# Expert weights split into 128-column tensors with one offset, and offsets loaded at TensorE's waits

## The edit

Each 128-column chunk of the expert weights becomes a tensor of its own, so that all chunks of an expert lie at the same offset, which the registers hold; it was an offset per expert to which each chunk added its own. The host's layout of the weights and the loads and splits of them follow. The offsets of phases 0 and 1 are loaded before the first transpose of sorted rows, those of phase 2 between state products, those of phase 3 where they were. Some semaphore waits of TensorE are left out or stand earlier.

```diff
-        eng.dma_start(t["wd0"][:, :], io["wd0"]).then_inc(self.s_down, 16)
+        for c in range(NC):
+            eng.dma_start(t["wd0"][c][:, :], io["wd0"][:, E * P * c:E * P * c + E * P]).then_inc(self.s_down, 16)
...
-        w1h = sb("w1h", [P, (E + 1) * FF], F16)
-        w1l = sb("w1l", [P, (E + 1) * FF], F16)
-        wd1 = sb("wd1", [P, (E + 1) * FF], F32)
+        w1h = [sb(f"w1h{c}", [P, (E + 1) * P], F16) for c in range(NC)]
+        w1l = [sb(f"w1l{c}", [P, (E + 1) * P], F16) for c in range(NC)]
+        wd1 = [sb(f"wd1{c}", [P, (E + 1) * P], F32) for c in range(NC)]
...
-            def load_offsets(u):
-
-                ph, j = sorted_tile(u)
-                if j % CHUNK == 0:
-                    eng.wait_ge(s_weight_offsets, ph + 1)
-                    js = chunk_tiles(j // CHUNK)
+            def load_offsets(ph, chunks=range(CHUNKS)):
+
+                eng.wait_ge(s_weight_offsets, ph + 1)
+                for c in chunks:
                     _, values = nc.values_load_multi_w_load_instructions(
-                        at_w[0:1, ph % 2, js], engines=[mybir.EngineType.PE], min_val=0, max_val=(E - 1) * FF,
+                        at_w[0:1, ph % 2, chunk_tiles(c)], engines=[mybir.EngineType.PE], min_val=0,
+                        max_val=(E - 1) * P,
...
             def up_products(u):
                 if sorted_tile(u):
-                    load_offsets(u)
-                    l, first = sorted_tile(u)[0] // 2, weight_at[u]
-
-                    eng.wait_ge(s_sorted_read, sorted_before(u) + 1)
+                    ph, j = sorted_tile(u)
+                    if ph == 3 and j % CHUNK == 0:
+                        load_offsets(ph, (j // CHUNK,))
+                    l, at = sorted_tile(u)[0] // 2, bass.ds(weight_at[u], P)
+
+                    if not (u + 1 < UNITS and sorted_tile(u + 1)):
+                        eng.wait_ge(s_sorted_read, sorted_before(u) + 1)
...
-                wait(eng, s_activated, u - 1)
+                if l == 0:
+
+                    wait(eng, s_hidden, u - 1)
+                else:
+                    wait(eng, s_activated, u - 1)
...
                 for c in range(NC):
                     o = AB[u % 2][:, P * c:P * c + P]
-                    at = bass.ds((2 - l) * first + P * c, P)
-                    eng.matmul(o, wh[:, at], xh, start=True, stop=False)
-                    eng.matmul(o, wh[:, at], xlo, start=False, stop=False)
-                    mm = eng.matmul(o, wl[:, at], xh, start=False, stop=True)
+                    eng.matmul(o, wh[c][:, at], xh, start=True, stop=False)
+                    eng.matmul(o, wh[c][:, at], xlo, start=False, stop=False)
+                    mm = eng.matmul(o, wl[c][:, at], xh, start=False, stop=True)
                 mm.then_inc(s_gate_products, 1)
                 if l == 0:
-
-                    wait(eng, s_hidden, u - 1)
                     for c in range(NC):
                         o = UB[u % 2][:, P * c:P * c + P]
-                        at = bass.ds(2 * first + FF + P * c, P)
-                        eng.matmul(o, wh[:, at], xh, start=True, stop=False)
...
+                        eng.matmul(o, wh[NC + c][:, at], xh, start=True, stop=False)
...
             def down_products(u):
...
                 if l == 0:
-                    eng.wait_ge(s_hidden, u + 1)
+                    if u + LAG2 >= 2 * TILES:
+                        eng.wait_ge(s_hidden, u + 1)
...
-                wait(eng, s_shared_added, shared_before(u))
+                if l == 1:
+                    wait(eng, s_shared_added, shared_before(u))
                 for c in range(NC):
-                    mm = eng.matmul(DB[:, 0:D], hid[:, u % HR, P * c:P * c + P],
-                                    wd[l][:, bass.ds(first + P * c, P)], start=c == 0, stop=c == NC - 1)
+                    mm = eng.matmul(DB[:, 0:D], hid[:, u % HR, P * c:P * c + P], wd[l][c][:, at], start=c == 0,
+                                    stop=c == NC - 1)
...
             ranks(1)
+            load_offsets(0)
+            load_offsets(1)
             sorted_turn(0)
...
             for n in range(LAG2 + 3, AHEAD):
+                if n - LAG2 - 3 < CHUNKS:
+                    load_offsets(2, (n - LAG2 - 3,))
                 state_products(1, n)
...
-            def w1_high(e):
+            def w1_high(m):
+                n = (E + 1) * P // 2
                 eng.wait_ge(s_w1_loaded, 16)
-                eng.activation(w1h[:, FF * e:FF * e + FF], stage[:, FF * e:FF * e + FF], ACT.Copy).then_inc(s_w1_high, 1)
+                eng.activation(w1h[m // 2][:, n * (m % 2):n * (m % 2) + n], stage[:, n * m:n * m + n],
+                               ACT.Copy).then_inc(s_w1_high, 1)
```

More of the change, by code:

```diff
@@ L163, in sync @@
         eng.wait_ge(self.s_loaded, 16 * len(loads))
-        eng.wait_ge(self.s_down, 16)
+        eng.wait_ge(self.s_down, 16 * NC)
         eng.wait_ge(self.s_cleared, 16 * B)
@@ L576, in high_up @@
                 wait(eng, s_up_loaded, 16 * i + 16)
-                eng.activation(t["w0h"][:, bass.ds(2 * FF * i + FF * c, FF)], wst[:, FF * c:FF * c + FF],
+                eng.activation(t["w0h"][i][:, FF * c:FF * c + FF], wst[:, FF * c:FF * c + FF],
                                ACT.Copy).then_inc(s_up_high, 1)
@@ L728, in low_up @@
                 wait(eng, s_up_high, 2 * i + c + 1)
-                at = bass.ds(2 * FF * i + FF * c, FF)
-                eng.tensor_tensor(t["w0l"][:, at], wst[:, FF * c:FF * c + FF], t["w0h"][:, at],
+                at = slice(FF * c, FF * c + FF)
+                eng.tensor_tensor(t["w0l"][i][:, at], wst[:, at], t["w0h"][i][:, at],
                                   ALU.subtract).then_inc(s_up_low, 1)
@@ L845 @@
 UNITS = SPARSE_3 + TILES
+SORTED_FIRST = (0, TILES, SPARSE_2, SPARSE_3)
 TURN_1 = SHARED_0 - 2
@@ L860, in sorted_tile @@
 def sorted_tile(u):
-    for phase, first in enumerate((0, TILES, SPARSE_2, SPARSE_3)):
+    for phase, first in enumerate(SORTED_FIRST):
         if first <= u < first + TILES:
@@ L1017, in _ @@
             eng.dma_start(stage, io["up1"]).then_inc(s_w1_loaded, 16)
-            eng.dma_start(wd1[:, :], io["wd1"]).then_inc(s_wd1_loaded, 16)
+            for c in range(NC):
+                cs = slice((E + 1) * P * c, (E + 1) * P * c + (E + 1) * P)
+                eng.dma_start(wd1[c][:, :], io["wd1"][:, cs]).then_inc(s_wd1_loaded, 16)
             for c in range(CHUNKS):
@@ L1100, in _ @@
             weight_at = {}
-            def load_offsets(u):
-                ph, j = sorted_tile(u)
-                if j % CHUNK == 0:
-                    eng.wait_ge(s_weight_offsets, ph + 1)
-                    js = chunk_tiles(j // CHUNK)
+            def load_offsets(ph, chunks=range(CHUNKS)):
+                eng.wait_ge(s_weight_offsets, ph + 1)
+                for c in chunks:
                     _, values = nc.values_load_multi_w_load_instructions(
-                        at_w[0:1, ph % 2, js], engines=[mybir.EngineType.PE], min_val=0, max_val=(E - 1) * FF,
+                        at_w[0:1, ph % 2, chunk_tiles(c)], engines=[mybir.EngineType.PE], min_val=0,
+                        max_val=(E - 1) * P,
                         skip_runtime_bounds_check_because="the number of an expert was clamped to E - 1 before")
                     for i, value in enumerate(values):
-                        weight_at[u + i] = value
+                        weight_at[SORTED_FIRST[ph] + CHUNK * c + i] = value
             def up_products(u):
                 if sorted_tile(u):
-                    load_offsets(u)
-                    l, first = sorted_tile(u)[0] // 2, weight_at[u]
-                    eng.wait_ge(s_sorted_read, sorted_before(u) + 1)
+                    ph, j = sorted_tile(u)
[4 more added lines that the diff above has]
+                        eng.wait_ge(s_sorted_read, sorted_before(u) + 1)
                     xh, xlo = xgT[:, u % HR, 0, :], xgT[:, u % HR, 1, :]
@@ L1122, in up_products @@
                     b, k = shared_tile(u)
-                    l, first = 1, E * FF
+                    l, at = 1, slice(E * P, E * P + P)
                     eng.wait_ge(s_xl, 2 * b + 2)
@@ L1126, in up_products @@
                     xh, xlo = high(xT[:, cols])[:, 1::2], xl[:, cols]
-                wait(eng, s_activated, u - 1)
+                if l == 0:
+                    wait(eng, s_hidden, u - 1)
+                else:
+                    wait(eng, s_activated, u - 1)
                 if u == SHARED_0:
-                    eng.wait_ge(s_w1_low, E + 1)
+                    eng.wait_ge(s_w1_low, 2 * NC)
                 wh, wl = up[l]
@@ L1134, in up_products @@
                     o = AB[u % 2][:, P * c:P * c + P]
-                    at = bass.ds((2 - l) * first + P * c, P)
-                    eng.matmul(o, wh[:, at], xh, start=True, stop=False)
-                    eng.matmul(o, wh[:, at], xlo, start=False, stop=False)
-                    mm = eng.matmul(o, wl[:, at], xh, start=False, stop=True)
```

(52 more changed lines are left out.)

## The program it belongs to

```python
x = L0_attn_x                                        # (2, 1024, 128) float32
x = _layernorm(x + _L0_attn_ref(x, ...))             # 16 heads
x = _layernorm(x + _L0_ffn_ref(x, ...))
x = _layernorm(x + _L1_attn_ref(x, ...))             # convolution and scan
x = _layernorm(x + _L1_ffn_ref(x, ...))

# L0_ffn: E, I, K = (8, 512, 2)
logits = x_flat @ gate_w.T
top_v, top_i = jax.lax.top_k(logits, K)
# for each expert:
hidden = jax.nn.silu(x_flat @ wge.T) * (x_flat @ wue.T)
acc + we[:, None] * (hidden @ wde.T)

# L1_ffn: 8 experts, top 2, and one shared expert, d_ff = 512
def _mlp(x, w_fc, w_proj):
    return jnp.square(jax.nn.relu(x @ w_fc.T)) @ w_proj.T
for e in range(E):
    out = out + _mlp(flat, w_fc[e], w_proj[e]) * combine[:, e:e + 1]
out = out + _mlp(flat, shared_fc, shared_proj)
```

## Where the time went without the edit

| | |
|---|---|
| median of three runs (lowest to highest) | 1105.9 us (1104.31 to 1107.48) |
| the profiled execution's own time | 1107.37 us |
| its span in the profile | 1105.5 us |
| mean granted TensorE clock | 0.924 of full speed |
| TensorE busy (matmul) | 937.2 us, 85% |
| TensorE weight loads | 864.3 us, 78% |
| VectorE, ScalarE, GpSimd busy | 729.2, 770.0, 501.4 us |
| matmuls of the down products, L1166 | 864 records, 126.0 us busy |

### Its profile

The page is one execution under the profiler, slowest core; times in us unless marked ns, Lnnn a source line. Parts: engine busy times, 40 slices in busy tenths (PEclk is TensorE's granted clock), DMA queues, the critical chain, the costliest instruction groups (busy, mean ns, idle before and its releaser), DMA issues. The chain is left out here.

```text
span 1105.5 us, 34857 instructions
## 1 busy us (share of the span) xinstructions
PE 937.2 (85%) x13676; PEld 864.3 (78%) x13676; DVE 729.2 (66%) x1464; ACT 770.0 (70%) x1276; POOL 501.4 (45%) x385
## 2 busy tenths in 40 slices
PE   3889999999999999999999544999979479899940
PEld 2778999989989999899899534887859458889830
DVE  6699988998889889988898542422349759410202
ACT  5689998999889889899897233433355166587841
POOL 5466654655556546555562235302318252043423
PEclk8799999999999999999999756999998779899975
DMA  8300000000000000000000223112101002023211
GB/s 266 98 2 21 3 3 22 3 3 22 3 21 3 2 22 3 3 22 2 22 2 3 86 105 99 42 52 66 45 25 29 6 27 68 11 61 95 62 53 43
DMA packets 42268, 42.14 MB, mean 38 GB/s; under 512 B 5504, under 2 KB 37248, under 8 KB 41728
## 3 DMA queue, kind: packets, MB, share of 16 engines
q1 hardware_dynamic: 38016, 31.51, 9.4%
q0 software_dynamic: 4096, 8.40, 2.7%
HBM read 25.60 MB, written 14.29 MB: 36 GB/s over the span
## 5 line engine op out<-in xcount | busy, mean ns | idle before, releaser
L556 ACT ACTIVATE Pr<-SC,cur_nesc,cur_esc 128x1024 f32<-128x1024 f32 x256 | 309.9, 1211 | 33.8 <-PE SC L416 17.3
L653 DVE TENSOR_TENSOR Pl<-Pr 128x1024 f16<-128x1024 f32 x224 | 287.8, 1303 | 44.6 <-ACT Pr L556 42.8
L415 PE MATMUL SC<-QK 128*128 128x256 f16 x1024 | 238.8, 274 | 1.0 <-ACT QK L538 1.0
L416 PE MATMUL SC<-QK 128*128 128x256 f16 x1024 | 238.9, 274 | 0.0
L441 PE MATMUL OP<-V,Pr 128*128 128x65 f16 x2048 | 214.4, 192 | 5.9 <-DVE Ob L675 5.8
L443 PE MATMUL OP<-V,Pr 128*128 128x64 f16 x2048 | 215.3, 195 | 0.0
L445 PE MATMUL OP<-V,Pl 128*128 128x65 f16 x2048 | 214.1, 191 | 0.0
L441 PEld LDWEIGHTS OP<-V,Pr 128*128 128x128 bf16 x2048 | 191.0, 97 | 12.7 <-issue 8.2
L443 PEld LDWEIGHTS OP<-V,Pr 128*128 128x128 bf16 x2048 | 190.0, 97 | 2.5
L445 PEld LDWEIGHTS OP<-V,Pl 128*128 128x128 f16 x2048 | 190.7, 99 | 0.0
L788 POOL TENSOR_TENSOR stk<-nrm,stk 128x512 f16<-128x512 f32 x64 | 75.1, 1174 | 147.7 <-DVE stk L635 147.7
(11 more groups left out here) (191 smaller groups left out, 2204.6 us busy)
## 6 DMA issues: line engine op xcount, KB each, us to landing
ys<-yb SPq DMA_DIRECT2D x92, 64.0 KB
xg<-xs SPq DMA_DIRECT2D x12, 384.0 KB, 4.4
wst<-in_up SPq DMA_DIRECT2D x8, 512.0 KB
xs<-zero SPq DMA_DIRECT2D x2, 1472.0 KB
scratch<-in_up SPq DMA_DIRECT2D x1, 2304.0 KB, 8.4
wd<-in_wd SPq DMA_DIRECT2D x1, 2304.0 KB, 13.5
wd<-in_wd SPq DMA_DIRECT2D x1, 2048.0 KB
QK<-in_wqkv SPq DMA_DIRECT2D x4, 384.0 KB, 7.4
```

What stands on the lines that cost most here:

```text
L415: eng.matmul(out, QK[:, b, 1, key:key + P], rhs, start=True, stop=False)
L416: mm = eng.matmul(out, QK[:, b, 2, key:key + P], rhs, start=False, stop=True)
L556: eng.activation(Pr[:, n % PB, :, :], SC[s % 2][:, :, :], ACT.Exp, bias=cur_nesc[:, b:b + 1], scale=cur_esc[:, b:b + 1]).then_inc(s_exps, 1)
L653: eng.tensor_tensor(Pl[:, n % PB, :, :].rearrange("p a b -> p (a b)"), pr, high(pr)[:, 1::2], ALU.subtract).then_inc(s_low_probs, 1)
```

## Forecast, written ahead of the run

The prediction took TensorE as the limit in the first expert layer, its turns stretched by offset loadings and computed offsets. Savings of 12 + 5 + 3 + 2 = 22 us gave 1084 us, between 1075 and 1094.

## On the chip

Change in run time: -2.6%.

| | before | after |
|---|---|---|
| median | 1105.16 us (four runs, 1104.31 to 1107.48) | 1075.78 us (four runs, 1075.24 to 1077.41) |
| ratio, 95% interval | | 0.974 (0.9728 to 0.9752) |
| profiled execution, own time and span | 1107.37, 1105.5 us | 1075.24, 1073.5 us |
| TensorE busy (matmul) | 937.2 us, 85% | 913.9 us, 85% |
| TensorE clock | 0.924 | 0.925 |

The kernel is 29.4 us faster in the medians; the two profiled executions differ by 32.0 us (spans of 1105.5 and 1073.5 us), and what follows is read from them, one of each kernel. Where the time came from is read from marks that both traces have: the end of the first load of sorted rows, the transposes after the first mixture, the router's logits of each half, and the end of the last store of products. First the chain of waits of the kernel before (start us, us, what), then that of the kernel after.

What follows compares the result with a forecast made beforehand.

Steps and rivals of the forecast that it cites:

- A loading of offsets costs 1.6 us, and the eight of the first mixture leave the path: 12 us: First expert layer: eight loadings of 1.6 us each move ahead of the first transpose, into TensorE's waiting time; about 12 us saved.
- One shared offset and fewer waits bring the turn to about 2.6 us, 5 us: First expert layer: a tile's turn falls from 2.73 to about 2.6 us; 6 us over 46 tiles, 5 counted.
- the 0.15 us between chunks: First expert layer: delay before a next chunk's first matmul, whose offset is computed, against 0.06 us within a chunk.
- full-pitch turn of about 2.5 us: First expert layer: a tile's unstretched turn, 24 x 0.055 + 0.11 for transposes + 1.05 for the down product.
- In the second mixture the first half's loadings move in among the state products of the scan, 3 us: Second expert layer: first half's loadings move into the state products, where TensorE is partly the limit; 3 us saved, an estimate.
- The last half of the second mixture recovers faster from each loading that stays, 2 us: Second expert layer, last half: its four loadings stay, with faster recovery from each; 2 us saved.
- the 5 forecast: Second expert layer as a whole: 3 us from the first half's loadings and 2 us from the last half's faster recovery.
- The attention stays: Attention before the first expert layer: some 630 us, forecast to stay unchanged.
- The feared cost of 46 offsets held in registers at once: First expert layer: dearer offset uses make a turn 3.15 us, kernel about 1113 us; slower by over 0.3% given 0.04.

## Afterwards

### Why the prediction was right, and which of its terms was off

The main cause: in the first mixture TensorE is limited by its own instruction stream, not by its matmuls or by another engine, and the change takes three kinds of work out of that stream. The first mixture went from 138.1 to 113.7 us, 24.4 us, which is most of the gain of 29.4. With one kind put back at a time it took 10.35 us more for the loadings of offsets, 7.7 us for the old waits and 5.25 us for offsets computed anew for each chunk, 23.3 us together. In medians the three gave +14.5, +9.95 and +3.6 us.

- "A loading of offsets costs 1.6 us, and the eight of the first mixture leave the path: 12 us": right in kind, a little high. With the loadings alone put back, eight cost 10.35 us in the first mixture, 1.3 each. Moved ahead of the first transposes, they did fit into the time in which TensorE waits for sorted rows: it still waits 21.4 us there, and waited 21.8.
- "One shared offset and fewer waits bring the turn to about 2.6 us, 5 us": this is the term that was mis-sized. The turn came to 2.455 us, and the two were worth 5.25 + 7.7 = 13.0 us. The prediction had read the 0.15 us between chunks as the computing of an offset, though they stand only at the end of a turn and the offsets alone were worth 0.11 us a turn; it had lumped the waits in with a few words, and had then given the stretched turn back only in part. The fewer waits were the larger part. Its full-pitch turn of about 2.5 us was nearly the measured one; it only didn't trust that the turn would get there.
- What the waits cost was not what they wait for. With two waits added that had been fulfilled long before, the first mixture took 7.8 us more, as with the old ones (7.7 us). With a fourth wait in the turn that shares an instruction with other work it took 0.0 us more. So the costly ones are the waits that are the second at their place and become an instruction of their own: two in nearly every turn, 86 in the compiled list, which gives an estimate of 7.8 / 86 = 0.09 us each. The Trainium skill, "Perfetto Trace Analysis", section "Sequencer Loop", says that the sequencer pushes an engine instruction into a queue, where it waits for its semaphores, and executes a control instruction itself. If a wait with an instruction to itself is of the second kind, it takes stream time even when it is fulfilled, and the two runs agree with that: 7.8 us against 0.0.
- "In the second mixture the first half's loadings move in among the state products of the scan, 3 us": with the loadings put back the rest of that mixture took 2.3 us more. The stretch with the state products took the same with four loadings in it (81.6 us) as with one (81.7 us).
- "The last half of the second mixture recovers faster from each loading that stays, 2 us": too large. From its first transposes to its last it took 45.0 us before (1010.38 to 1055.40) and 43.9 after (979.66 to 1023.60), so 1.1 us. With the own offsets alone put back it took 0.3 us more, with the waits alone 0.4.
- The second layer as a whole, from the logits of the first half to the last store, gained 5.1 us for the 5 forecast, but the split is not shown: with the loadings alone put back it took 2.3 us more, with the own offsets alone 0.4 less and with both 5.05 more. Most of what the two cost beyond their sum lies in the stretch with the state products (83.4 us with both, 81.7 and 80.6 with one); the cause stays open.
- "The attention stays": the load of sorted rows ended 1.9 us sooner, at 674.9 us, but in three kernels that run the same program up to there it ended at 677.2 to 678.0 us. It can't be counted as a gain of the change.
- The feared cost of 46 offsets held in registers at once, which would have made a turn 3.15 us long, did not appear: a turn got cheaper, 2.73 to 2.455 us.

So the direction and the main mechanism held, work taken out of TensorE's instruction stream where that stream is the limit. The gain was 29.4 us for 22 forecast, because the turn's stretching went away in full, and the time (1075.78 us) lies only 0.8 us inside the fast end of the range of 1075 to 1094 us.

Left open: the three kinds alone don't sum exactly to the whole (23.3 for 24.4 us in the first mixture), and it isn't known why offsets and loadings cost 5.05 us together in the second layer and 1.9 us as the sum of the two alone.

### What to carry to other kernels

Where an engine runs many short instructions (0.06 us apart here), count what stands between them: register arithmetic, loads of registers and waits with an instruction to themselves use the same stream, and where it is the limit each of the three showed in the time, also a wait that is long fulfilled. Where it isn't, they need not show: in the second mixture, whose turns have half as many short matmuls and took 1.73 to 1.86 us, 44 such waits cost 0.1 us. Leave out a wait that an earlier one implies, or keep it to one wait at a place, so that it shares an instruction. Lay data out so that the run-time offset is one register for all chunks, and load registers where the engine waits anyway.

### What the runs showed of the hardware

- A fulfilled wait with an instruction to itself took about 0.09 us of TensorE's stream in the first mixture (7.8 us for 86); one more wait a turn that shares an instruction took nothing that can be seen (0.0 us in 46 turns). In the second mixture 44 waits of their own took 0.1 us over the stretches that hold them, 0.4 in its last half alone.
- A loading of six offsets into TensorE's registers took 1.3 us in the midst of the first mixture (10.35 us for eight). Among the state products of the scan four of them took no more than one did in its old place (81.6 and 81.7 us); no run has that stretch without any.
- The stream's delay shows at the end of a turn: in a turn with the two added waits the gate and up products start 0.05 to 0.06 us apart, and the down product starts 0.33 us after the last of them, for 0.07 us without. A likely reading is that the down products (about 1 us) let the stream run ahead, and that the turn slows down where that lead is used up. This reading is from the timelines; no run changed the lead alone.
- TensorE's busy time fell by 17.7 us in the first mixture at an equal number of matmuls (1,519 and 1,518), so a high busy share (129.4 of 138 us before) did not mean that the matmuls were the limit.
